# One input tile of five rows for the conditioning vector and the scaling rows, transposed between the first fills, and reordered first steps

### What is the reference?

```python
x = L0_attn_q                                   # (4, 1024, 128)
mod = (silu(L0_c) @ L0_wmod).reshape(4, 6, 1, -1)
sa, ca, ga, sb, cb, gb = (mod[:, i] for i in range(6))
ga = (2 * (ga >= 0) - 1) * maximum(abs(ga), 0.25)
gb = (2 * (gb >= 0) - 1) * maximum(abs(gb), 0.25)
h = layernorm(x) * (1 + ca) + sa
# attention of h: the 512 keys are scaled by rows 0, 256, 512, 768 of h
scale = h[:, ::256].reshape(4, -1)
qk = einsum('bsd,btd->bst', h, k) * scale[:, None, :]
x = x + ga * einsum('bst,btv->bsv', softmax(qk), v)
h = layernorm(x) * (1 + cb) + sb
# 8 experts, the best 2 of each token by h @ Wr + br
x = x + gb * sum_e weight_e * (gelu(h @ W1[e] + b1[e]) @ W2[e] + b2[e])
```

### What was edited?

The first input becomes one tile of five rows: four scaling rows and the conditioning vector as a fifth. TensorE does 4 fills, waits for the tile, transposes it into a bank of PSUM, and does 5 more fills; ScalarE and VectorE read the vector as the fifth column of that bank. The two modulation columns are written by ScalarE. VectorE's first steps stand in another order.

```diff
--- before.py
+++ after.py
@@ -15,7 +15,7 @@
 EPS = 1e-5
 
 
-FILL_START, FILL_NORM = 9, 2
+FILL_FIRST, FILL_START, FILL_NORM = 4, 5, 2
 
 
 def adaln_block(nc, first, x, wm_first, k, late, w, gates, out):
@@ -36,7 +36,6 @@
     HC = H // P
     T = KC * P
     GT = TT * P
-    C_COL = D
     WM_B = 0
     V_COL = WM_B + 4 * D
     B1_COL = V_COL + KC * D
@@ -52,7 +51,7 @@
     NMSK = 2
     LOW_POOL = 2
     HI_BY_DMA = 5
-    assert D == P and T == GT == H and late.shape[1] == NL and first.shape[1] == C_COL + 1 and HC == TT == KC == 4
+    assert D == P and T == GT == H and late.shape[1] == NL and first.shape == (KC + 1, D) and HC == TT == KC == 4
 
     with ExitStack() as ctx:
         def sb(name, shape, dt=F32):
@@ -63,7 +62,7 @@
 
 
         x_sb = sb("x_sb", [P, TT, D])
-        first_sb = sb("first_sb", [P, first.shape[1]])
+        first_sb = sb("first_sb", [KC + 1, D])
         wm_first_sb = sb("wm_first_sb", [P, 2 * D])
         k_sb = sb("k_sb", [P, KC, D])
         late_sb = sb("late_sb", [P, NL])
@@ -127,7 +126,6 @@
         outT = sb("outT", [P, GT])
 
         xk_sb = first_sb[0:KC, 0:D]
-        c_col = first_sb[:, C_COL:C_COL + 1]
 
         WM_SA, WM_CA = (wm_first_sb[:, i * D:(i + 1) * D] for i in range(2))
         WM_GA, WM_SB, WM_CB, WM_GB = (late_sb[:, WM_B + i * D:WM_B + (i + 1) * D] for i in range(4))
@@ -154,6 +152,7 @@
         NO = len(ps_o)
         ps_last = (ps_o[(E - 1) % NO], ps_o[E % NO])
         ps_fill, ps_fill2 = ps[5], ps[7]
+        c_col = ps[6][:, KC:KC + 1]
         ps_kcols = ps[7]
 
         first_in, x_in, wm_first_in, k_in = map(sem, ("first_in", "x_in", "wm_first_in", "k_in"))
@@ -162,7 +161,7 @@
         gbc_in = [sem(f"gbc_in{e}") for e in range(E)]
         whi_in = {e: sem(f"whi_in{e}") for e in range(HI_BY_DMA, E)}
         gates_out = sem("gates_out")
-        names = """zeroed ident_ready cexp c1 crec sil_ready mod_ps mod_ready mod2_copied mod2_step gb_ready mod2_ready
+        names = """zeroed ident_ready cexp cT_ps c1 crec sil_ready mod_ps mod_ready mod2_copied mod2_step gb_ready mod2_ready
             ga_ps ga_step ga_ready k_stat k_aggr k_var k_rstd xkh_ready kfac_ps kfac_ready kraw_ps kraw_ready kcols_ps kT_ready
             vg_ready stat1 aggr1 var1 rstd1 xhat1 ht_ps ht_ready scores_ready nmax_ready exp_done pt_ps pt_ready
             av_done rinv_ready x2_done stat2 aggr2 var2 rstd2 xhat2 h2_ps h2_ready h2_hi h2_split x2T_ps
@@ -288,6 +287,9 @@
 
 
                 pe.wait_ge(s["ident_ready"], 1)
+                fill(FILL_FIRST, ps_fill)
+                pe.wait_ge(first_in, 16)
+                pe.transpose(ps[6][:, 0:KC + 1], first_sb[:, :], ident[0:KC + 1, 0:KC + 1]).then_inc(s["cT_ps"], 1)
                 fill(FILL_START, ps_fill)
                 pe.wait_ge(wm_first_in, 16)
                 pe.wait_ge(s["sil_ready"], 1)
@@ -481,7 +483,7 @@
 
                 act.wait_ge(s["zeroed"], 1)
                 table(ACT.Exp, 0)
-                act.wait_ge(first_in, 16)
+                act.wait_ge(s["cT_ps"], 1)
                 act.activation(sil[:, 0:1], c_col, ACT.Exp, scale=-1.0).then_inc(s["cexp"], 1)
 
 
@@ -495,6 +497,9 @@
                     act.activation(whi[:, e, :], wraw[:, e, :], ACT.Copy).then_inc(s["w_hi_act"], 1)
 
 
+                act.wait_ge(s["mod_ps"], 1)
+                act.activation(mod[:, SA:SA + 1], ps_mod[:, SA * P:SA * P + 1], ACT.Copy)
+                act.activation(mod[:, CA:CA + 1], ps_mod[:, CA * P:CA * P + 1], ACT.Copy, bias=1.0).then_inc(s["mod_ready"], 1)
                 act.wait_ge(s["kraw_ps"], 1)
                 act.activation(kraw[:, :], ps_k[:, :], ACT.Copy).then_inc(s["kraw_ready"], 1)
                 act.wait_ge(s["mod_ready"], 1)
@@ -595,16 +600,18 @@
 
                 dve.wait_ge(first_in, 16)
                 dve.bn_stats(kst[:, :], xk_sb).then_inc(s["k_stat"], 1)
+                dve.wait_ge(s["k_stat"], 1)
+                dve.bn_aggr(kmv[:, :], kst[:, :]).then_inc(s["k_aggr"], 1)
+                dve.wait_ge(s["k_aggr"], 1)
+                dve.tensor_scalar(krs[:, 0:1], kmv[:, 1:2], EPS, None, ALU.add).then_inc(s["k_var"], 1)
                 dve.wait_ge(s["cexp"], 1)
                 dve.tensor_scalar(sil[:, 1:2], sil[:, 0:1], 1.0, None, ALU.add).then_inc(s["c1"], 1)
-                dve.wait_ge(s["k_stat"], 1)
-                dve.bn_aggr(kmv[:, :], kst[:, :]).then_inc(s["k_aggr"], 1)
                 dve.wait_ge(s["c1"], 1)
                 dve.reciprocal(sil[:, 2:3], sil[:, 1:2]).then_inc(s["crec"], 1)
-                dve.wait_ge(s["k_aggr"], 1)
-                dve.tensor_scalar(krs[:, 0:1], kmv[:, 1:2], EPS, None, ALU.add).then_inc(s["k_var"], 1)
                 dve.wait_ge(s["crec"], 1)
                 dve.tensor_tensor(sil[:, 3:4], c_col, sil[:, 2:3], ALU.mult).then_inc(s["sil_ready"], 1)
+                dve.wait_ge(s["k_rstd"], 1)
+                dve.tensor_scalar(xkh[:, :], xk_sb, kmv[:, 0:1], krs[:, 1:2], ALU.subtract, ALU.mult).then_inc(s["xkh_ready"], 1)
 
 
                 def statistics(t):
@@ -630,24 +637,17 @@
                 dve.wait_ge(x_in, 16)
                 statistics(0)
                 statistics(1)
-                statistics(2)
                 variances(0)
-
-                dve.wait_ge(s["k_rstd"], 1)
-                dve.tensor_scalar(xkh[:, :], xk_sb, kmv[:, 0:1], krs[:, 1:2], ALU.subtract, ALU.mult).then_inc(s["xkh_ready"], 1)
                 add_eps(0)
-                statistics(3)
-                variances(1)
-
-                dve.wait_ge(s["mod_ps"], 1)
-                dve.tensor_copy(mod[:, SA:SA + 1], ps_mod[:, SA * P:SA * P + 1])
-                dve.tensor_scalar(mod[:, CA:CA + 1], ps_mod[:, CA * P:CA * P + 1], 1.0, None, ALU.add).then_inc(s["mod_ready"], 1)
-                add_eps(1)
 
                 dve.wait_ge(s["kfac_ps"], 1)
                 dve.wait_ge(s["mod_ready"], 1)
                 dve.tensor_scalar(kfac[:, :], ps_kfac[:, 0:KC], mod[:, CA:CA + 1], mod[:, SA:SA + 1],
                                   ALU.mult, ALU.add).then_inc(s["kfac_ready"], 1)
+                statistics(2)
+                statistics(3)
+                variances(1)
+                add_eps(1)
                 normalize(0)
                 dve.wait_ge(s["kraw_ready"], 1)
                 dve.wait_ge(s["kcols_ps"], 1)
@@ -933,7 +933,7 @@
     for core in range(NCORES):
         b = core // per_batch
         scaling = q[b, ::S // 4]
-        first = np.concatenate([np.tile(scaling, (P // len(scaling), 1)), c[b][:, None]], axis=1)
+        first = np.concatenate([scaling, c[b][None]], axis=0)
         maps.append({"first": np.ascontiguousarray(first), "x": rows(tokens[core]), "wm_first": np.ascontiguousarray(wmod[:, :2 * D]),
                      "k": rows(k[0]), "late": np.ascontiguousarray(late), "w": w})
     nc = build_program({name: a.shape for name, a in maps[0].items()})
```

### Where does the old version spend its time?

One profiled execution on the slowest core, in us unless ns is written; L12 is line 12 of the kernel. 1 busy time (PEld: TensorE's weight loads), 2 busy tenths in 40 slices (PEclk: granted clock), 3 DMA queues, 4 the chain that ended last, 5 costly groups with the idle time before them and its releaser, 6 DMA issues.

```text
span 73.4 us, 1448 instructions; the slowest of 8 cores (72.7 to 73.4 us)
## 1 busy us (share of the span) xinstructions
PE 66.7 (91%) x357; PEld 55.6 (76%) x357; DVE 57.8 (79%) x125; ACT 52.2 (71%) x81; POOL 13.1 (18%) x24
## 2 busy tenths in 40 slices
PE   0999989999989998999999999999999999999910
PEld 0996863598979797987888788788788788789900
DVE  0029797987489848979983989979999997999870
ACT  1610336896995998997999996999999996991000
POOL 3003701406363999000000000000000000000000
PEclk9999999999999999999999999999999999999998
DMA  0499999999920000699219979400000000000012
GB/s 0 136 273 227 262 295 346 333 328 337 328 121 9 4 0 0 179 284 337 76 25 198 220 192 356 157 0 0 0 0 0 0 13 0 0 0 0 0 49 94
DMA packets 3911, 9.50 MB, mean 129 GB/s; under 512 B 440, under 2 KB 952, under 8 KB 3904
## 3 DMA queue, kind: packets, MB, share of 16 engines
q1 hardware_dynamic: 3328, 7.58, 35.6%
q0 software_dynamic: 432, 1.57, 7.2%
q10 hardware_dynamic: 144, 0.26, 0.9%
HBM read 9.14 MB, written 0.28 MB: 128 GB/s over the span
## 4 chain that ended last, share of the span: by engine, by line
PE 76%; DVE 7%; ACT 7%; issue 5%; POOL 1%; DVEq 0%; ACTq 0%; POOLq 0%
PE ps L434 9%; PE ps L435 9%; PE ps L436 9%; PE ps L386 9%; PE ps L390 9%; PE ps L387 8%; PE ps L282 6%; PE ps L319 5%; PE ps L286 4%; DVE splo L772 3%; PE ps L337 3%; ACT L480 2%; PE ps L296 2%; ACT sphi L551 1%; DVE msk L891 1%
## 5 line engine op out<-in xcount | busy, mean ns | idle before, releaser
L540 ACT ACTIVATE gel<-ps,late_sb 128x512 f32<-128x512 f32 (+1 forms) x36 | 21.4, 637 | 1.6 <-PE ps L390 1.5
L772 DVE TENSOR_TENSOR splo<-gel,sphi 128x1024 fp32r<-128x1024 f32 x16 | 19.6, 1227 | 3.7 <-ACT sphi L551 3.5
L551 ACT ACTIVATE sphi<-gel 128x1024 fp32r<-128x1024 f32 x14 | 14.8, 1062 | 1.7
L434 PE MATMUL ps<-sphi,wlo 128*128 128x512 f32 (+1 forms) x40 | 14.0, 349 | 0.1
L435 PE MATMUL ps<-splo,whi 128*128 128x512 f32 (+1 forms) x40 | 13.9, 348 | 0.0
L436 PE MATMUL ps<-sphi,whi 128*128 128x512 f32 (+1 forms) x40 | 13.9, 346 | 0.0
L386 PE MATMUL ps<-h2hi,wlo 128*128 128x512 f32 (+1 forms) x34 | 12.9, 383 | 0.6 <-ACT h2hi L531 0.4
L387 PE MATMUL ps<-h2hi,whi 128*128 128x512 f32 (+1 forms) x34 | 12.3, 367 | 0.0
L390 PE MATMUL ps<-h2lo,whi 128*128 128x512 f32 (+1 forms) x34 | 11.7, 372 | 0.0
L434 PEld LDWEIGHTS ps<-sphi,wlo 128*128 128x128 f32 x40 | 7.5, 189 | 1.4 <-issue 0.3
L435 PEld LDWEIGHTS ps<-splo,whi 128*128 128x128 f32 x40 | 7.6, 189 | 1.1
(11 more groups left out here) (109 smaller groups left out, 84.5 us busy)
## 6 DMA issues: line engine op xcount, KB each, us to landing
wraw<-w SPq DMA_DIRECT2D x8, 512.0 KB, 11.5
gbc<-gates SPq DMA_DIRECT2D x8, 256.0 KB, 7.2
whi<-w POOLq DMA_DIRECT2D x3, 512.0 KB, 7.1
late_sb<-late SPq DMA_DIRECT2D x1, 284.0 KB, 6.2
x_sb<-x ACTq DMA_DIRECT2D x1, 256.0 KB, 4.1
k_sb<-k SPq DMA_DIRECT2D x1, 256.0 KB, 5.0
late_sb<-late SPq DMA_DIRECT2D x1, 256.0 KB, 5.2
out<-outT SPq DMA_DIRECT2D x2, 128.0 KB, 1.7
```

Source lines behind the costliest of these rows:

```text
L434: pe.matmul(to[:, c], lo, sphi[:, e % 2, j, c], start=(j == 0), stop=False)
L540: act.activation(gel[:, e % 2, j, c], (ps_early[j] if e == 1 and j < 2 else ps_u[j])[:, c], ACT.Gelu, bias=b1c[:, n:n + 1]).then_inc(s["ge ...
L551: act.activation(split_part(sphi, e, part), split_part(gel, e, part), ACT.Copy).then_inc(s["sp_hi_act"], 1)
L772: dve.tensor_tensor(split_part(splo, e, part), split_part(gel, e, part), split_part(sphi, e, part).bitcast(F32), ALU.subtract).then_inc(s[ ...
```

### How fast was the old version?

| what | before |
|---|---|
| median of 3 runs | 75.05 us |
| profiled execution: time, span of its slowest core | 75.21 us, 73.4 us |
| spans of the 8 cores | 72.7 to 73.4 us |
| PE, DVE, ACT busy, share of the span | 91%, 79%, 71% |
| first transfer (64.5 KB): issue to landing | 3.9 us |
| first modulation weights (128 KB): issue to landing | 3.8 us |
| first score product starts | 10.24 us |

### Did it help?

Slower: a run takes 1.3% more time than it did.

The change made the kernel slower: 76.17 us, median of 4 runs (75.95 to 76.26), against 75.04 us before. The ratio is 1.0127, with a 95% interval of 1.01 to 1.0153.

A forecast was written before the change was run, and what follows sets the result against it. The prediction took the chain of short dependent steps before the first score, held up by TensorE's queue, as the bound. The first score moves from 10.24 to near 11.0, and this 0.75 us loss reaches the end: 75.8 us, 75.1 to 76.3.

The forecast's parts named there:

- The order on VectorE: Between key factor and first normalization: statistics of tiles 2 and 3, two aggregates and the epsilon step add some 0.9 us.
- The first score near 11.0: First score product on TensorE, behind normalization (9.35 to 9.95), two transposes and gate products: starts near 11.0, not 10.24.
- The two column writes on ScalarE: Modulation columns: two steps of 0.2 us in sequence, where VectorE took 0.23 together; key factor ends near 8.45, not 8.15.
- The transpose among the fills: On TensorE's queue ahead of the modulation products: about 0.2 us more, so the products end near 7.6, not 7.37.
- the early vector: Conditioning vector ready near 5.2 us from the small first transfer; gains nothing by itself, nine fills still precede the products.
- The prediction's way to a faster kernel: Products start before 5.5 if the granted clock lifts later fills; everything 0.7 us sooner, 74.6 us; faster by over 0.5%: 0.13.
- The size of the loss: First score's delay of 0.75 us should reach the end, since little behind it has slack; 75.8 us forecast.

### Why was the prediction right in its direction and short in its size?

**Main cause of the measured outcome.** The change put the statistics of tiles 2 and 3, their aggregates and the epsilon step between the key factor and the first normalization on VectorE. The normalization then started 1.17 us after the factor instead of 0.20, while VectorE had idled 1.43 us ahead of the factor, and TensorE idled 0.87 us for the normalized tiles. With those steps alone moved in the old kernel the time rose by 0.97% (0.58% to 1.35%); with them alone put back in the changed kernel it fell from 76.17 to 75.41 us, 0.25% above before (0.08% to 0.41%).

**The order on VectorE.** The prediction priced these steps at some 0.9 us on the path; they took 0.97. This was right, and it named the idle time ahead of the factor.

**The first score near 11.0.** It started at 11.04, on the path that was forecast, through the normalized tiles and the gate products, but by two misses that cancel. The normalization was forecast for 9.35 and came at 9.08, since the factor was forecast too late. From there to the score the prediction left 1.65 us for the transposes and the gate products, and these took 1.96 (9.08 to 11.04). The trace of before has that length already: from the normalization at 8.07 to the end of the gate products at 10.02 (9.29 and 0.73) it is 1.95 us. TensorE's timeline before:

```profile
8.81 0.41 PE L286 MATMUL ps<-ident,xh 128*128 128x128 f32 x2
...
9.29 0.73 PE L349 MATMUL ps<-sil,late_sb 128*128 128x1 f32 x6
...
10.24 1.10 PE L319 MATMUL ps<-kT,ht 128*128 128x512 f32 x2 [0.23 <-DVE kT L654]
```

Before, the first score waited last for the key product. After, the key product, which the prediction put at 9.95, started at 9.60 and was done before TensorE was free for the scores.

**The two column writes on ScalarE.** This term was mis-sized too. The prediction added two steps of 0.2 us end to end, behind products that end near 7.6, and put the factor's end at 8.45. In the trace after, the products end at 7.49 by the chain of waits (6.62 and 0.87), the two writes start 0.06 to 0.07 us apart and end 0.23 us after the first began, as VectorE's two did before, and the factor ends at 8.19. ScalarE's timeline after:

```profile
7.57 0.17 ACT L501 ACTIVATE mod<-ps 128x1 f32<-128x1 f32 x1 [3.11 <-PE ps L298]
...
7.63 0.17 ACT L502 ACTIVATE mod<-ps 128x1 f32<-128x1 f32 x1
```

With the columns on VectorE and the order put back the kernel took 75.34 us, against 75.41 with them on ScalarE. The Trainium skill, "ScalarE: Activation LUTs", section "What ACT_TABLE_LOAD costs", says that activations back to back overlap by about 93 ns; by these rows it is 0.10 to 0.11 us (0.17 less 0.06 to 0.07), so the trace agrees to about 0.02 us.

**The transpose among the fills.** The prediction gave it 0.2 us on TensorE's queue and saw no gain from the early vector, because nine fills still stood ahead of the products. It had the products end 0.23 us later. The vector was indeed written from 5.07 or 5.08 on all cores, and the products did not start before 6.17 to 6.41. The transpose took the 0.20 of its row in the chain, but weight loading also stopped for 0.23 us ahead of it. So the products started about 0.5 later on most cores (5.90 on the middle cores before, 6.40 after). On the core that the prediction read they started only 0.23 later (6.18, then 6.41): there the vector had come late before (written until 6.04), and weight loading stood idle ahead of the products:

```profile
6.15 0.93 PEld L296 LDWEIGHTS ps<-sil,wm_first_sb 128*128 128x128 f32 x4 [0.33 <-issue]
```

So on that core the 0.23 came out in the start of the products by two misses: a gain that the prediction held to be nothing, and a loss of 0.5 that it put at 0.2. Their end there came 0.11 later (7.38, then 7.49). The prediction's way to a faster kernel, with the later fills sped up so that the products start before 5.5, did not come: the ten pieces behind the transpose took 2.22 to 2.50 us, where 18 had taken 4.18. Its 74.6 us does not follow either, as 0.7 less than the 75.8 reckoned is 75.1. One fill less, with the order put back, brought the time from 75.41 to 75.15 us, no different from before (ratio 0.9984 to 1.0007).

**The size of the loss.** The prediction forecast 75.8 us: it took a loss of 0.75 us from the first score of the profiled core of before and said that it would reach the end. From slowest core to slowest core the first score moved by 0.80 (10.24 to 11.04), and that did reach the end. But the profiled time grew by 1.05 us (75.21 to 76.26), and the medians by 1.13. The other 0.25 of the profiled time stands behind the first score: from there to its end the slowest core needed 63.15 us before and 63.40 after, and both lie within what the 8 cores of either kernel show, 63.1 to 63.4. Before, one late core with a short rest set the time; after, three cores start the first score at 11.04, and the one with the longest rest of the three sets it. This is read from one execution of each kernel. The 0.08 up to the 1.13 is less than executions of one kernel differ (75.00 to 75.37 before).

The late core of before was one of eight: its first tile was in use at 5.05 us, that of the seven others at 4.18 to 4.53, and its first score came 0.66 behind the median core (10.24 against 9.58). Against the median core the first score moved by 1.22 us. So that 0.75 came near the move of the first score is in part luck of that core. By the runs the moved steps alone cost 0.97%, and all the rest of the change 0.25% of the time of before; the forecast of 75.8 is 1.0% above before, and the moved steps alone gave 75.84 us. Which part of that rest makes the 0.25% was not isolated; one fill less took it back.

### What carries over to other kernels?

When an engine waits ahead of a step, put independent work ahead of that wait, not behind it: behind it the work delays whatever follows. Making an input ready earlier pays only if nothing else stands ahead of its user, so look at the user's own queue first. Take a sum from several cores: the slowest core of one profile may be late for a reason that the change removes.

### What had not been expected of the hardware

The small first transfer came sooner, but not more evenly. VectorE first used the five-row tile at 2.53 to 3.31 us, that is 1.5 to 2.25 us after its issue at 1.06, a spread of 0.78 over the 8 cores. ScalarE's first use of the vector was at 4.18 to 5.05 us before, a spread of 0.87, and at 4.27 or 4.28 on every core after: the spread no longer shows because TensorE's transpose, behind the fourth fill, comes later than the tile on every core. The Trainium skill, "DMA: Bandwidth & Descriptors", section "Anatomy of one DMA — SWDGE (gpsimd) path", gives about 2.0 us for the fixed part of a transfer issued by GpSimd; the times to first use here, of a transfer issued by SyncE, lie around that figure.

TensorE's weight loading stood still ahead of the transpose on all 8 cores, though its input had been in use on VectorE since 3.31 at the latest. Timeline after, weight loads of the slowest core:

```profile
3.92 0.18 PEld L292 LDWEIGHTS ps<-ident,first_sb 5*128 5x128 f32 x1 [0.23 <-issue]
```

The idle time was 0.22 or 0.23 us on each core. The later transpose of four rows (L301) has the same 0.22 or 0.23 us ahead of it on the three cores whose modulation products take 1.06 us, and none on the other five, where these take 0.61 to 0.82. No run here took that stop apart, so its cause stays open.

That difference between the cores also orders their first scores after: 11.04 on the three with 1.06, 10.35 to 10.57 on the three with 0.61. It does not make the loss, as three cores take 1.06 to 1.19 before too, and three 1.06 with the order put back. The granted clock reads 1.00 on all of them, so its cause stays open too.
